# A graph network's kernel on one core: segment rows loaded ahead of the weights' pieces, the experts' list made one stage earlier, and part of a table built by ScalarE

## What was changed

In the edges SyncE's program order changes: the loads of the destination rows (`rows`) and of the segment row (`seg_rows`) of group n + 2 come first in an iteration, then the wait for the scans, the store of the tops, and only then the stores of the piece split two groups ago. The list of the experts' steps is computed by VectorE at the end of the choice's loop, ahead of its part of the 12 pieces, into tiles that outlive the stage; the experts' GpSimd program starts without a wait for it and issues its first loads in another order. In the selection ScalarE makes the half of `value` that holds the weights, 16 scaled copies a round, and VectorE's first comparison of a round is now that of the rows.

```diff
@@ -359,8 +359,6 @@
                     rows(n)
                     seg_rows(n)
                 for n in range(EG):
-                    if n >= 2:
-                        parts_of(n - 2)
                     if n + 2 < EG:
                         rows(n + 2)
                         seg_rows(n + 2)
@@ -368,6 +366,8 @@
                     sp.wait_ge(shifted, n + 1)
                     for k, e in ((0, 0), (1, P - 1)):
                         sp.dma_start(tops[k][n * G * HEADS:(n + 1) * G * HEADS].rearrange("(q o) -> q o", o=1), top[n % 2][:, e:e + 1]).then_inc(tops_out[n % 2], 16)
+                    if n >= 2:
+                        parts_of(n - 2)
                     whole_piece(n)
                     sp.wait_ge(sum_empty, (n + 1) * G)
                     for k, e in ((0, 0), (1, P - 1)):
@@ -760,6 +760,12 @@
         r1, r2, r3 = m.sb("r1", [P, GR]), m.sb("r2", [P, GR]), [m.sb(f"r3{b}", [P, GR]) for b in range(2)]
         comp, scaled = ([m.sb(f"{n}{b}", [P, 2, GR]) for b in range(NS)] for n in ("comp", "scaled"))
         m1, m2, m3 = m.sb("m1", [2 * R_IN, P]), m.sb("m2", [P, P]), m.sb("m3", [P, 2, P])
+
+        starts, number, lane = m.sb("starts", [P, XMAX]), m.sb("number", [P, BLOCKS]), m.sb("lane", [P, 1])
+        kept, over_start, blocks = m.sb("kept", [P, EXPERTS]), m.sb("over_start", [P, EXPERTS, XMAX]), m.sb("blocks", [P, EXPERTS])
+        unit, upto, past = m.sb("unit", [P, EXPERTS]), m.sb("upto", [P, EXPERTS]), m.sb("past", [P, BLOCKS, EXPERTS])
+        expert, before, spot, again = (m.sb(n, [P, BLOCKS]) for n in ("expert", "before", "spot", "again"))
+        b_in = m.sem("b_in")
         m_in, rbf_in, r_out, comp_in = m.sem("m_in"), m.sems("rbf_in"), m.sems("r_out", NS), m.sems("comp_in", NS)
         radial_full, radial_empty = m.sem("radial_full"), m.sem("radial_empty")
         scaled_ready = m.sem("scaled_ready")
@@ -812,6 +818,8 @@
                     rows_in_of(g)
                 for t, name in ((m1[:, :], "M1_pair"), (m2[:, :], "M2_pair"), (m3[:, :, :], "M3_pair")):
                     sp.dma_start(t, d[name]).then_inc(m_in, 16)
+                for t, name in ((starts, "block_starts"), (number, "block_number"), (lane, "part_id")):
+                    sp.dma_start(t[:, :], d[name]).then_inc(b_in, 16)
                 for u in range(2):
                     radial_in(u)
                 for g in range(4, NG):
@@ -937,8 +945,6 @@
                     then(dve.scalar_tensor_tensor(at, from_e, -float(SKIP), fit, ALU.add, ALU.mult))
                     then(dve.tensor_reduce(top[:, t], at.rearrange("p e t -> p t e"), AX.X, ALU.add))
                     dve.tensor_scalar(slot[:, t], top[:, t], float(SKIP), None, ALU.add).then_inc(slots_ready, 1)
-                    if q == SG - 1:
-                        dve.tensor_copy(s.counts[:, :], run[:, SG, :])
 
                 def scale_radial(u):
                     dve.wait_ge(radial_empty, 4 * (u // 2) + 3 + u % 2)
@@ -958,6 +964,31 @@
                     for part, late in ((logits, 3), (choose, 4), (place, 5)):
                         if n + 1 - late in ends:
                             part(ends.index(n + 1 - late))
+
+                dve.memset(unit[:, :], 1.0)
+                dve.wait_ge(b_in, 48)
+                then(dve.tensor_scalar(kept[:, :], run[:, SG, :], float(CAP), None, ALU.min))
+                then(dve.tensor_tensor(over_start[:, :, :], each(kept[:, :], XMAX), over(starts[:, :], EXPERTS), ALU.is_gt))
+                then(dve.tensor_reduce(blocks[:, :], over_start[:, :, :], AX.X, ALU.add))
+                then(dve.tensor_tensor_scan(upto[:, :], unit[:, :], blocks[:, :], 0.0, ALU.mult, ALU.add))
+
+                then(dve.tensor_tensor(past[:, :, :], over(upto[:, :], BLOCKS), each(number[:, :], EXPERTS), ALU.is_le))
+                then(dve.tensor_reduce(expert[:, :], past[:, :, :], AX.X, ALU.add))
+                then(dve.tensor_tensor(past[:, :, :], past[:, :, :], over(blocks[:, :], BLOCKS), ALU.mult))
+                then(dve.tensor_reduce(before[:, :], past[:, :, :], AX.X, ALU.add))
+                then(dve.tensor_tensor(spot[:, :], number[:, :], before[:, :], ALU.subtract))
+                then(dve.tensor_scalar(spot[:, :], spot[:, :], float(P), lane[:, 0:1], ALU.mult, ALU.add))
+                then(dve.tensor_scalar(before[:, :], expert[:, :], float(STRIDE // BT), None, ALU.mult))
+                then(dve.tensor_tensor(spot[:, :], spot[:, :], before[:, :], ALU.add))
+
+                then(dve.tensor_scalar(before[:, :], lane[:, 0:1].to_broadcast([P, BLOCKS]), float(EXPERTS * STRIDE // BT), None, ALU.add))
+                then(dve.tensor_tensor(s.entries[:, :], spot[:, :], before[:, :], ALU.min))
+                then(dve.tensor_scalar(expert[:, :], expert[:, :], float(EXPERTS - 1), None, ALU.min))
+                then(dve.memset(again[:, 0:2], 0.0))
+                then(dve.tensor_tensor(again[:, 2:BLOCKS], expert[:, 2:BLOCKS], expert[:, 0:BLOCKS - 2], ALU.is_equal))
+                then(dve.tensor_scalar(spot[:, :], expert[:, :], float(P), lane[:, 0:1], ALU.mult, ALU.add))
+                dve.tensor_copy(s.whose[:, :], spot[:, :])
+                dve.scalar_tensor_tensor(s.weights[:, :], again[:, :], float(SKIP), spot[:, :], ALU.mult, ALU.add)
                 for i in range(4 * EXPERTS - GE_PIECES):
                     dve.wait_ge(high_ready, i + 1)
                     dve.tensor_tensor(whole[i % W][:, :].bitcast(FR), whole[i % W][:, :], high[i % W][:, :].bitcast(F32), ALU.subtract).then_inc(low_ready, 1)
@@ -1100,14 +1131,7 @@
         biases = [m.sb(f"biases{b}", [P, HC + C]) for b in range(NB)]
         st, mv, sd = m.sb("st", [P, BT, 6]), m.sb("mv", [P, 2, BT, 2]), m.sb("sd", [P, 2, BT])
         zeros = m.sb("zeros", [P, 4, C])
-
-        starts, number, part = m.sb("starts", [P, XMAX]), m.sb("number", [P, K]), m.sb("part", [P, 1])
-        kept, over_start, blocks = m.sb("kept", [P, EXPERTS]), m.sb("over_start", [P, EXPERTS, XMAX]), m.sb("blocks", [P, EXPERTS])
-        ones, upto = m.sb("ones", [P, EXPERTS]), m.sb("upto", [P, EXPERTS])
-        past = m.sb("past", [P, K, EXPERTS])
-        expert, first, at, same = (m.sb(n, [P, K]) for n in ("expert", "first", "at", "same"))
-        entries, weights, whose = (m.sb(n, [P, K], I32) for n in ("entries", "weights", "whose"))
-        c_in, own, listed, zeros_made, filled, cleared = (m.sem(n) for n in ("c_in", "own", "listed", "zeros_made", "filled", "cleared"))
+        own, zeros_made, filled, cleared = (m.sem(n) for n in ("own", "zeros_made", "filled", "cleared"))
         tab_in, rows_in, scattered = m.sems("tab_in", RT), m.sems("rows_in", R), m.sems("scattered", R)
         w1_in, w2_in, biases_in = m.sems("w1_in"), m.sems("w2_in"), m.sems("biases_in", NB)
         stats_ready, sd_ready, xn_ready, turned, x_ready, x_split = (
@@ -1126,8 +1150,6 @@
         with nc.Block() as block:
             @block.sync
             def _(sp):
-                for t, name in ((starts, "block_starts"), (number, "block_number"), (part, "part_id")):
-                    sp.dma_start(t[:, :], d[name]).then_inc(c_in, 16)
                 sp.wait_ge(zeros_made, 1)
                 for i in range(40):
 
@@ -1186,20 +1208,21 @@
...
+                entries_of(0)
+                first_weights(0)
+                for k in range(1, 3):
+                    entries_of(k)
+                pool.wait_ge(cleared, R)
+                gather(0)
+                biases_of(0)
+                gather(1)
+                second_weights(0)
+                biases_of(1)
+                gather(2)
                 pool.memset(zeros[:, :, :], 0.0).then_inc(zeros_made, 1)
-                pool.wait_ge(listed, 1)
-                for k in range(3):
-                    entries_of(k)
-                first_weights(0)
-                pool.wait_ge(cleared, R)
-                for k in range(3):
-                    gather(k)
-                second_weights(0)
-                for k in range(2):
-                    biases_of(k)
                 for k in range(3, 5):
                     entries_of(k)
                 for k in range(K + LAG):
@@ -1307,31 +1330,6 @@
                     yield
                     dve.tensor_tensor(r[:, :, :], r[:, :, :], safe[:, :, :], ALU.add).then_inc(y_ready, 1)
 
-
-                dve.memset(ones[:, :], 1.0)
...
-                then(dve.tensor_tensor(entries[:, :], at[:, :], first[:, :], ALU.min))
-                then(dve.tensor_scalar(expert[:, :], expert[:, :], float(EXPERTS - 1), None, ALU.min))
-                then(dve.memset(same[:, 0:2], 0.0))
-                then(dve.tensor_tensor(same[:, 2:K], expert[:, 2:K], expert[:, 0:K - 2], ALU.is_equal))
-                then(dve.tensor_scalar(at[:, :], expert[:, :], float(P), part[:, 0:1], ALU.mult, ALU.add))
-                dve.tensor_copy(whose[:, :], at[:, :])
```

(40 more changed lines are left out.)

## The computation

```python
x = x + _L0_gnn_ref(_layernorm(x), src, dst, ...)     # attention over the edges: scores, softmax
                                                      # by destination, weighted sum of h[edge_src]
x = x + _L0_ffn_ref(_layernorm(x)[None], ...)[0]      # top-1 of 8 experts, capacity 3125 rows each
x = x + _L1_gnn_ref(_layernorm(x), edge_index, ...)   # messages with radial weights, node update
x = x + _L1_ffn_ref(_layernorm(x)[None], ...)[0]      # FFN on the 9,999 rows of largest weight

# _L0_gnn_ref
m = jax.ops.segment_max(scores, edge_dst, num_segments=N)
ex = jnp.exp(scores - m[edge_dst])
denom = jax.ops.segment_sum(ex, edge_dst, num_segments=N)
# _L0_ffn_ref
idx = jnp.argmax(probs, axis=-1)
pos = (jnp.cumsum(one_hot, axis=0) * one_hot).sum(-1).astype(jnp.int32) - 1
kept = pos < C
hmid = jax.nn.relu(jnp.einsum('ecd,edf->ecf', buf, w1) + b1[:, None, :])
ybuf = jnp.einsum('ecf,efd->ecd', hmid, w2) + b2[:, None, :]
# _L1_ffn_ref
_, idx = jax.lax.top_k(weights, k)
sel_idx = idx[:, :kk]
```

## Where the time went without the edit

| what | value |
| --- | --- |
| median of 3 runs | 3168.58 us (3164.58 to 3172.12) |
| profiled execution, its own time | 3160.74 us |
| profiled span | 3159.0 us, mean granted TensorE clock 0.917 |
| busy | PE 2650.8 us (84%), PEld 2378.4, DVE 2172.3 (69%), ACT 1837.8 (58%), POOL 1644.7 (52%) |
| edges | 0 to about 387 us |
| choice of experts | about 387 to 663 us |
| experts' stage begins | 663.65 us |
| selection | 2516 to 2644 us |
| one scaled copy of 128x256 by ScalarE (L1236) | 474 ns mean, x172 |
| one round of the table's products on TensorE (L2694) | 4.61 us |

### One profiled run, no edit

How to read it: one execution, slowest core, us unless ns; L and a number is a source line. 1 busy time by engine, 2 the same in 40 slices (tenths; PEclk the granted TensorE clock), 3 DMA queues, 4 the chain that set the end, 5 groups by cost and what they waited for, 6 DMA issues and landing times. The chain is left out here.

```text
span 3159.0 us, 54629 instructions
## 1 busy us (share of the span) xinstructions
PE 2650.8 (84%) x18588; PEld 2378.4 (75%) x18588; DVE 2172.3 (69%) x6220; ACT 1837.8 (58%) x4038; POOL 1644.7 (52%) x1578
## 2 busy tenths in 40 slices
PE   6567499329999999999998688959989646999997
PEld 5456334129999999999998466737779635999997
DVE  5467578538777777777776577748967686566564
ACT  4446378416667666676665677739968501444443
POOL 7467637756777777777773455321111103456552
PEclk8779699659999999999999899979999868999999
DMA  8777689752132332332331333216757501111110
GB/s 260 235 227 209 198 242 240 220 187 65 55 113 59 124 129 80 122 127 84 127 127 38 126 101 109 82 60 216 242 171 243 195 0 28 35 43 48 46 40 31
DMA packets 160037, 401.32 MB, mean 127 GB/s; under 512 B 65286, under 2 KB 69526, under 8 KB 156880
## 3 DMA queue, kind: packets, MB, share of 16 engines
q1 hardware_dynamic: 64896, 182.92, 19.1%
q0 software_dynamic: 94240, 193.73, 19.1%
q10 hardware_dynamic: 624, 21.19, 1.8%
HBM read 596.38 MB, written 161.70 MB: 240 GB/s over the span
## 5 line engine op out<-in xcount | busy, mean ns | idle before, releaser
L1383 PE MATMUL bank<-moe_x_high,moe_w 128*128 128x256 f32 x2752 | 501.7, 284 | 1.9 <-DVE moe_x_low L1343 1.9
L1383 PEld LDWEIGHTS bank<-moe_x_high,moe_w 128*128 128x128 f32 x2752 | 431.7, 193 | 2.3 <-DVE moe_x_low L1343 2.3
L1395 PE MATMUL bank<-moe_w,moe_h_high 128*128 128x256 f32 x1376 | 396.7, 288 | 0.0
L1383 PE MATMUL bank<-moe_x_low,moe_w 128*128 128x256 f32 x1376 | 390.9, 284 | 0.0
L1397 PE MATMUL bank<-moe_w,moe_h_low 128*128 128x256 f32 x1376 | 389.8, 283 | 0.0
L1396 PE MATMUL bank<-moe_w,moe_h_high 128*128 128x256 f32 x1376 | 389.6, 283 | 0.0
L1244 ACT ACTIVATE moe_h_raw<-bank,moe_biases 128x256 f32<-128x256 f32 x688 | 356.8, 519 | 27.3 <-PE bank L1383 25.3
L1245 ACT ACTIVATE moe_h_high<-bank,moe_biases 128x256 fp32r<-128x256 f32 x688 | 360.7, 524 | 0.0
L1355 DVE TENSOR_TENSOR moe_h_low<-moe_h_raw,moe_h_high 128x256 fp32r<-128x256 f32 x688 | 278.1, 425 | 16.8 <-ACT moe_h_high L1245 5.1
L1383 PEld LDWEIGHTS bank<-moe_x_low,moe_w 128*128 128x128 f32 x1376 | 265.6, 193 | 0.0
L1396 PEld LDWEIGHTS bank<-moe_w,moe_h_high 128*128 128x128 f32 x1376 | 264.4, 192 | 0.0
(11 more groups left out here) (414 smaller groups left out, 7988.3 us busy)
## 6 DMA issues: line engine op xcount, KB each, us to landing
rt_rows<-scratch_X SPq DMA_DIRECT2D x40, 512.0 KB
scratch_D<-moe_zeros SPq DMA_DIRECT2D x40, 512.0 KB
ns_rows<-scratch_X SPq DMA_DIRECT2D x40, 512.0 KB, 3.7
ns_dd<-scratch_D POOLq DMA_DIRECT2D x40, 512.0 KB, 5.0
nu_rows<-scratch_X SPq DMA_DIRECT2D x40, 512.0 KB, 3.6
out<-nu_base POOLq DMA_DIRECT2D x40, 512.0 KB, 3.6
ge_whole<-in_moe_w SPq DMA_DIRECT2D x20, 512.0 KB, 6.2
rt_comp<-in_sh_row SPq DMA_DIRECT2D x80, 128.0 KB
```

Of the source, the lines that this page charges most:

```text
L1383: last = pe.matmul(bank, w1_of(k, which, c, f), xs[:, c, :], start=(c == 0 and xs is x[0] and which == 0), stop=(c == 1 and xs is x[1]))
L1395: pe.matmul(out, h[0][:, f, rows_j], w2_of(k, 0, f), start=(f == 0), stop=False)
```

## Forecast, written ahead of the run

Three stretches, each bounded by something else: edges by segment row waits, capped by GpSimd and DMA; experts by the list; selection by VectorE's products. 24 + 13 + 11 = 48 us, so 3121 us, between 3098 and 3142.

## On the chip

The kernel now needs 1.5% less time.

The changed kernel takes 3115.21 us (median of 4 runs, 3112.05 to 3124.07) against 3167.52 us before: ratio 0.9847, 95% interval 0.9833 to 0.9862, so 52 us faster. The prediction was 3121 us.

A forecast was written before the change was run, and what follows sets the result against it.

The forecast's parts named there:

- Edges, forecast 24 us: Edges: segment row load issued before the wait for the piece's split; 24 us gained with the neighbouring iterations.
- 72.2 us of VectorE's waits for the row: Edges: VectorE's 14 waits for the segment row before its comparison; most of the 72.2 us should vanish.
- GpSimd's idle 52.4 us: Edges: GpSimd's waits for late-freed buffers, taken as a cap on the gain since it is saturated elsewhere.
- The DMA's cap: Edges, 100 to 180 us: 221 and 226 GB/s can rise to at most 301, so 80 us become about 59.
- 3 us for the neighbours: Edges: allowance for neighbouring iterations, beyond 80 us becoming about 59, within the 24 us taken.
- its way to the other side: SyncE between stores and next load delays segment rows, copies take 474 ns each, edges gain nothing: could end at 3180 us.
- Experts, forecast 13 us: Experts' stage start: GpSimd no longer waits for the list (663.65 to 674.97) and weights load earlier; 13 us.
- the list would be free: Choice's stage: the list's steps move under GpSimd's slot writes, which end that stage, so they should cost nothing.
- the weights' earlier load: Experts' stage start: weights' load moves up one place in addition, worth 1.3 us or two.
- Selection, forecast 11 us: Selection, ten rounds: VectorE's fourth product, 1.49 us a round, goes to ScalarE; 11 us gained.
- ScalarE's small copy: Selection: estimated at 0.25 us each, sixteen take 4 us behind a 1.5 us comparison.
- the ring of two rounds: Selection: comparison and ScalarE's copies with TensorE's 4.61 us close a two-buffer ring of some 10.4 us.

## Review

### Why the prediction was nearly right, and where its steps missed

The kernel became 52 us faster, 3115.21 us, where 3121 us were forecast in a range of 3098 to 3142. The main cause is the edges: half of the gain comes from the load of the segment row, 8 KB that VectorE needs in every group. In SyncE's program it stood behind the wait for a weight piece's split and behind the two stores of that piece. In one iteration before, SyncE stood from 103.7 to 114.97 us until the split was done, and the row went out at 116.69. With the row's load put ahead of that wait the kernel gained 26 us (ratio 0.9905, interval 0.9885 to 0.9926); the experts' part alone gained 10 us and the selection alone 13 us. Together 49 us, so within the intervals the parts add up. The forecast had 24, 13 and 11 us for them: its errors, 2 us too little, 3 too much and 2 too little, nearly cancel in the sum, and that is luck.

**Edges, forecast 24 us: right in size, wrong in what limits it.** The prediction said that most of the 72.2 us of VectorE's waits for the row would vanish, and capped the gain by GpSimd's idle 52.4 us and by the DMA, for which it took the 301 GB/s of a neighbouring stretch as the most. The DMA's cap is the step that failed. It was reckoned over the 80 us from 100 to 180, with 3 us for the neighbours, but the six waits of about 9 us and more lie between 65 and 195 us. With the row's table loaded once, and the stores left in their place, these six rounds took 91.8 us instead of 130.1, the DMA moved 330 and 335 GB/s in two stretches, and the edges ended 34.9 us earlier instead of 26.8. What held the changed order back is the point that the prediction had set aside as its way to the other side: SyncE stands until a piece's two stores have landed before it may load the next piece (109.15 to 122.81 us in one iteration), and the next segment row waits behind it, which leaves 24 us of waits in 3 places. With the piece's load put behind the next rows these waits disappeared and the edges ended at 355.5 us instead of 360.7. The forecast of 24 us was close because a limit was taken too low where another, unpriced one stood; that is luck.

**Why a row that is issued still comes late.** Before the change one row went out at 94.89 us, and VectorE's comparison could start only at 109.31 us, after a wait of 9.99 us. The two stores in front of it are not what takes most of that time: with the edges' order changed a row that only loads stood in front of, the stores before them having landed, was still 12.2 us on its way (124.22 to 136.38), and another behind the same loads was used without a wait 6.6 us after its issue (107.16 to 113.72). What the two late ones have in common is a transfer from another queue that the prediction did not price: during the edges ScalarE's queue copies x to another tensor in ten transfers of about 2 MB. Before the change (start, length, instruction):

```profile
93.57 0.50 ACTq L579 DMA_DIRECT2D scratch_X<-in_x  x1
94.06 0.79 SPq L356 DMA_DIRECT2D ge_row<-in_dst_row  x1
94.89 1.23 SPq L340 DMA_DIRECT2D ge_seg<-in_dst_seg  x1
...
109.31 0.28 DVE L471 TENSOR_TENSOR ge_cut<-ge_seg 16x127 f32<-16x127 int32 x1 [9.99 <-DMA ge_seg<-in_dst_seg]
```

The six longest waits before the change (9.0 to 10.6 us), the three of the changed kernel and the three of the kernel with the edges' order alone all belong to rows that were issued 0.1 to 1.8 us after such a copy and used 11.6 to 15.0 us after their issue. In the last two kernels four other rows went out 0.5 to 1.5 us ahead of a copy, and VectorE waited for none of them. In the kernel before, once the copies were over, the longest wait was 3.2 us. No run moves or removes the copies, so their part is read from these times and not shown by a change. The Trainium skill, in "DMA: Bandwidth & Descriptors", section "Queues, rings and completion order", says that each DMA engine takes one queue's descriptors in the order of its ring. The trace agrees: of SyncE's queue the packets of the two stores moved first (94 to 98 us), then those of the 256 KB row load (100 to 108), and those of the segment row last (107.0 to 108.5), while the copy's moved from 97.7 to 104.7 us.

**Experts, forecast 13 us: right at the start of the stage, 3 us of it given back, and the list not free.** The first product came 13.0 us sooner. It was forecast that the list would be free under GpSimd's slot writes and that the weights' earlier load would add 1.3 us or two. With the list early and the loads in their old order, the first product came 10.1 us sooner after the last slot (27.3 instead of 37.4) and nothing was given back; the new order added 2.9 us, and then the first layer's span was 3.1 us longer, 1.9 us of it one visible stop of TensorE in front of the second block, whose weights are issued 5.9 us after the first product, and 1.1 us after it with the old order. The prediction counted the start and not the second load. That the stop is a wait for these weights is read from its place and from its absence with the old order; the trace names no releaser for it.

The list costs some 3 us in the choice's stage, where the forecast had nothing. VectorE makes it right after the last tile of slots; from that tile to GpSimd's last slot write it took 62.5 to 64.4 us in the five kernels without the list there, and 65.6, 65.9 and 67.1 us in the three with it. That is one execution of each kernel. The changed kernel's choice was 6.5 us longer to the last slot write than before (275.4 against 268.9 us), but about 3 of these had passed before the list began: its last tile of slots came 208.3 us after the stage's start, and 204.8 to 206.0 us after it in the other seven. Where they come from no run shows.

**Selection, forecast 11 us: right in its terms, with one step left out.** ScalarE's small copy, estimated at 0.25 us, costs 0.26 us in its row of sixteen (4.14 us), and the ring of two rounds, estimated at some 10.4 us, takes 10.44 us. The stage went from 129.3 to 117.7 us. Five pairs of rounds at 10.44 instead of 13.07 us would be 13 us, and the prediction took 11 without saying what the difference is. Part of it is TensorE's clock. The granted clock was at the lower of its two levels (0.50 of full speed, 1.2 GHz) before these rounds, in which TensorE was busy for 2.4 of 10 us, and it rose to 1.00 (2.4 GHz) in the first two rounds: their 64 products took 10.34 us, where two later rounds take 9.2, and VectorE waited 1.74 us for a buffer. With the selection alone changed the clock rose later, the 64 products took 11.76 us, the wait was 3.17 us, and the stage took 119.0 us. The Trainium skill, in "ScalarE: Activation LUTs", section "What ACT_TABLE_LOAD costs", gives an ACTIVATE 186 ns and 0.833 ns a column, 93 ns more for a scale read from a pointer, and an overlap of 93 ns between neighbours. By it, an estimate, a copy of 80 columns lasts 346 ns and the next starts 253 ns later; the trace agrees, with a median of 346 ns and 4.14 us for sixteen.

### What to carry to other kernels

A queue that carries both bulk stores and one small load on the critical loop should send the small load first, and no wait of the bulk work (for a split to be made, or for a transfer to land) may stand in front of it in the program: 16 rows of 128 numbers held a stage of 20 groups back by 35 us. Look at the other queues too: here a small load that was issued just behind another queue's 2 MB copy came 12 to 15 us after its issue, and one issued just ahead of it came in time. To find out what such a wait is worth, load the data once and for all in an experiment; here that was 8 us more than the reordering reached. When a stage's start is moved forward, ask next for the second use of the same resource: a load for the second block that is not moved forward with it gives the gain back.

### What the runs showed that was not expected

The DMA engines moved 335 GB/s over 40 us in the edges with the rows loaded once, at a busy share of 0.99, where the fastest stretch read before had 301 GB/s at 0.91. GpSimd's scarce resource is issuing: 29 to 31 indirect transfers fill 40 us (1.0 us each and 0.3 us between), and before and in every kernel with the edges changed the last 120 us of the gathers and scatters run at that rate.
